# Gram and mixing matrices turned by two VectorE block transposes instead of trips through DRAM, with folds by chunk and mixing products in 32-row tiles

## The chip, the cores and the metric

The program runs on the 8 cores of one Trainium2 chip. Each core takes 8 of the 64 sequences and does the whole layer on them; no core reads another core's results. The metric is the device time of the slowest core in microseconds (us). The profiled core is the slowest one of its execution, core 6.

## The reference, cut to what matters

The layer is cross attention, then a gated delta rule (16 heads of 128), then a quantised feed-forward. The change lies in the delta rule, which the reference computes step by step over 32 tokens:

```
def step(S, inp):
    qt, kt, vt, gt, bt = inp
    S = S * jnp.exp(gt)[..., None]
    err = jnp.einsum('bhk,bhkv->bhv', kt, S)
    delta = bt[..., None] * (vt - err)
    S = S + kt[..., None] * delta[:, :, None, :]
    ot = jnp.einsum('bhk,bhkv->bhv', qt, S)
    return (S, ot)
...
gate = (hidden_states @ Wg + bg).reshape(B, T, H, DV)
y = o * jax.nn.silu(gate)
y = y * jax.lax.rsqrt(jnp.mean(y * y, -1, keepdims=True) + EPS) * norm_w
return y.reshape(B, T, H * DV) @ Wo
```

The kernel uses a closed form of it. For each of the 128 pairs of head and sequence of a core, decayed products of keys with keys and of keys with queries form a 32x64 Gram matrix. A triangular solve turns it into a 32x32 mixing matrix. The output of all 32 tokens is then that matrix times the 32x128 values.

## The kernel before, in words

Bass code with one hand-written instruction list per engine and semaphores between them; the order on an engine is the order of the code. The delta rule runs in steps `s` over 8 chunks `k` of two heads each, and the LAG constants say how many steps a piece of work on chunk `k` lies behind.

**Gram loop (steps 0 to 10).** TensorE projects queries and keys (`project_qk`), VectorE adds the convolution taps (`add_taps`) and multiplies the products by the decays (`decayed`), GpSimd adds halves (`add_halves`), and TensorE folds the partial sums onto 32 partitions (`sum_halves`). `gram_out` on ScalarE copies two folded chunks at a time. The fold leaves a Gram row on each partition (the token `s`), with the pairs along the free axis. The solve needs one pair on each partition. SyncE therefore writes every copy into `g_dram` and reads it back as `a_bh` (`load_grams`).

**Values and gates (steps 8 to 18).** `value(k)` projects on TensorE, ScalarE applies the fourth tap (L1423), VectorE the other three in six instructions (`convolve_values`, L1481), ScalarE the SILU (L1427), TensorE transposes (`transpose_values`) and ScalarE copies (`values_out`). `gate(k)` projects the gates and ScalarE applies SILU (L1433). `gate(2)` waits for the SILU of gate 0, `value(7)` stands behind it in TensorE's list, and gate 0's SILU stands on ScalarE behind the SILU of values 5.

**Solve.** A Python generator hands VectorE one step of the solve after each convolution instruction, from chunk `BESIDE_SOLVE` = 4 on; what is left runs alone after chunk 7. A step pair (L1031, L1035) multiplies and subtracts for one row `r` from 31 down to 1. Three instructions at L1044 write finished ranges of rows (`FINAL`) into `m_bh`.

**Mixing trip.** Each finished range goes from `m_bh` to `m_dram`, and from there in four pieces into `bd`, a matrix with the four 32x32 mixing matrices of a 128-row tile on its diagonal and zeros elsewhere (`place_mixing`). GpSimd clears `bd` ahead of the Gram loop.

**Output stage (steps 18 to 28).** TensorE first runs `WARM` = 26 matmuls whose result nobody reads, once two ranges are finished, and then waits for `bd`. For each chunk it does 16 matmuls of 64x64 (values times `bd`, L1334), ScalarE copies the result (L1441), GpSimd multiplies by the gate (L1140), ScalarE squares (L1394), TensorE sums the squares (`token_sums`, L1216) and projects with `wo2` (`output`, L1269), and VectorE adds into `x_sb` (L1513). Float32 matmuls show as two records each in the trace.

## Time and profile before

| What | us |
|---|---|
| Three timed runs | 383.2, 391.21, 391.25 |
| Profiled execution, time | 384.27 |
| Profiled execution, span of core 6 | 382.5 |
| Spans of all cores | 377.5 to 382.5 |
| Busy on core 6: TensorE, VectorE, ScalarE, GpSimd | 321.3, 253.6, 184.1, 188.6 |
| Delta rule on core 6, first transpose to last addition | 189.8 to 360.1 |
| First mixing product to last addition | 330.0 to 360.1 |

The time of the profiled execution is the span and 1.8 us around it. Shares of busy time are means over stages with different limits, so the stages have to be read one by one. Start times in the rows below count from the first instruction of core 6.

### The profile page before, as it was taken

Reading aid. Unit: us, or ns where it says so; the run is one execution under the profiler, and the core shown is the slowest. Engines: PE = TensorE matmul, PEld = TensorE weight load, DVE = VectorE, ACT = ScalarE, POOL = GpSimd, SP = SyncE. Lnnn points to the kernel's source line nnn. Section 1 sums busy time; section 2 is a strip of 40 time slices with the busy share of each in tenths; the row PEclk is TensorE's granted clock in tenths of the full one; section 3 lists DMA queues with packets and bytes.
Section 4 is the critical chain, followed back from the end, with each engine's and each line's share of the span. In section 5 each row is a group of like instructions: output and inputs, shape, how many; then the busy total and the mean of one; then the engine's idle time right before and its main releaser. Section 6 shows DMA issues by size and latency. Waiting matters only on the chain. (4 is left out here: it accounts for less than half of the span.)

```text
span 382.5 us, 7819 instructions; the slowest of 8 cores (377.5 to 382.5 us)
## 1 busy us (share of the span) xinstructions
PE 321.3 (84%) x2994; PEld 204.8 (54%) x2994; DVE 253.6 (66%) x622; ACT 184.1 (48%) x361; POOL 188.6 (49%) x274
## 2 busy tenths in 40 slices
PE   2999898998999997999997789887897678399555
PEld 1334673444564554646775656665766564278422
DVE  0655117495756679560379999999979798046875
ACT  1446665464777795353046444454254532134042
POOL 6587997587994766731206122234825000267401
PEclk9998898898999999999999699999999999769966
DMA  7999900070000000500004981110130003100000
GB/s 172 260 317 297 239 0 1 20 216 0 0 2 0 0 4 4 215 0 2 0 4 109 288 306 32 31 36 25 30 84 2 1 29 56 27 4 3 1 2 27
DMA packets 21582, 27.20 MB, mean 71 GB/s; under 512 B 10152, under 2 KB 18600, under 8 KB 19880
## 3 DMA queue, kind: packets, MB, share of 16 engines
q1 hardware_dynamic: 21016, 26.63, 24.6%
q8 instruction: 24, 0.39, 0.4%
q14 instruction: 14, 0.11, 0.1%
q10 hardware_dynamic: 528, 0.07, 0.1%
HBM read 24.64 MB, written 2.03 MB: 70 GB/s over the span
## 5 line engine op out<-in xcount | busy, mean ns | idle before, releaser
L433 PE MATMUL xa_wide<-xa_wk,xa_ctxT 128*128 128x512 f32 x128 | 65.8, 644 | 7.4 <-DMA xa_wk<-in_L_xattn_Wk 7.4
L523 ACT ACTIVATE xa_sq<-xa_wide 128x1024 f32<-128x1024 f32 (+1 forms) x38 | 38.9, 1022 | 29.7 <-PE xa_wide L433 26.4
L718 POOL TENSOR_TENSOR xa_rk<-xa_rk,top_minus_half 128x16 f32<-128x16 f32 x16 | 47.1, 2946 | 1.3
L995 POOL TENSOR_TENSOR da_pairs<-da_prod 128x256 f32<-128x256 f32 x32 | 22.6, 727 | 44.3 <-DVE da_prod L1503 44.2
L568 DVE TENSOR_REDUCE xa_ssk<-xa_sq 128x8 f32<-128x1024 f32 x32 | 38.7, 1212 | 6.5 <-ACT xa_sq L523 6.4
L433 PEld LDWEIGHTS xa_wide<-xa_wk,xa_ctxT 128*128 128x128 f32 x128 | 23.8, 204 | 29.3 <-issue 27.5
L1180 PE MATMUL da_banks<-da_xnT,da_wvg 128*128 128x256 f32 x128 | 30.5, 385 | 8.1 <-ACT dw_wq L1433 6.1
L1481 DVE SCALAR_TENSOR_TENSOR da_kq<-da_banks,dw_taps,da_kq 128x248 f32<-128x248 f32 (+2 forms) x96 | 37.0, 455 | 0.3 <-ACT da_kq L1376 0.3
L1140 POOL TENSOR_TENSOR da_pairs<-da_pairs,dw_wq 128x512 f32<-128x512 f32 x8 | 10.1, 1268 | 44.8 <-ACT da_pairs L1441 44.8
L1180 PEld LDWEIGHTS da_banks<-da_xnT,da_wvg 128*128 128x128 f32 x128 | 23.3, 190 | 13.1 <-ACT dw_wq L1433 5.8
L600 DVE CUSTOM_DVE_ANT_0 xa_ssb<-xa_scores,xa_rkb 128x257 f32<-128x257 f32 x32 | 13.6, 424 | 24.7 <-issue 18.6
L582 DVE COPY xa_rkb<-xa_knorm 128x257 f32<-128x257 f32 x32 | 13.1, 411 | 17.6 <-PE xa_knorm L447 17.6
L1401 ACT ACTIVATE da_kq<-da_kq 128x512 f32<-128x512 f32 x16 | 10.1, 629 | 28.9 <-DVE da_kq L1481 28.8
L1481 DVE SCALAR_TENSOR_TENSOR da_kx<-da_banks,dw_taps,da_kx 128x248 f32<-128x248 f32 (+2 forms) x48 | 20.2, 459 | 5.2 <-ACT da_kx L1423 5.2
L1205 PE MATMUL da_banks<-da_kq,da_kx 32*64 32x64 f32 x1024 | 20.3, 226 | 3.3 <-DVE da_prod L1503 1.6
L1503 DVE TENSOR_TENSOR da_prod<-da_banks,da_E 128x512 f32<-128x512 f32 x32 | 20.6, 678 | 1.3 <-PE da_banks L1205 0.7
L1205 PEld LDWEIGHTS da_banks<-da_kq,da_kx 32*64 32x64 f32 x1024 | 17.7, 138 | 6.2 <-issue 5.7
L457 PE MATMUL xa_scores<-xa_ctxT,xa_qp 128*128 128x257 f32 x64 | 19.8, 391 | 1.0 <-DVE xa_mx L600 0.9
L528 ACT ACTIVATE xa_probs<-xa_ssb,xa_mneg 128x257 f32<-128x257 f32 x32 | 16.4, 512 | 8.6 <-DVE xa_mneg L603 8.6
L1490 DVE TENSOR_TENSOR_SCAN da_E<-da_banks,dw_diag 128x512 f32<-128x512 f32 x16 | 19.5, 1216 | 0.2
L457 PEld LDWEIGHTS xa_scores<-xa_ctxT,xa_qp 128*128 128x128 f32 x64 | 11.4, 192 | 13.3 <-issue 10.3
L1180 PE MATMUL da_banks<-da_xnT,dw_wq 128*128 128x256 f32 x64 | 17.1, 413 | 0.6 <-DVE da_kq L1481 0.6
(274 smaller groups left out, 689.6 us busy)
## 6 DMA issues: line engine op xcount, KB each, us to landing
dw_wk<-in_L_xattn_Wq SPq DMA_DIRECT2D x1, 2048.0 KB, 14.7
xa_wo<-in_L_xattn_Wo SPq DMA_DIRECT2D x1, 2048.0 KB, 22.7
dw_wq<-in_L_attn_Wq SPq DMA_DIRECT2D x1, 2048.0 KB, 11.2
dw_wk<-in_L_attn_Wk SPq DMA_DIRECT2D x1, 2048.0 KB, 8.7
da_wo<-in_L_attn_Wo SPq DMA_DIRECT2D x1, 2048.0 KB, 12.5
da_wvg<-in_L_attn_Wv SPq DMA_DIRECT2D x1, 2048.0 KB, 19.4
da_wvg<-in_L_attn_Wg SPq DMA_DIRECT2D x1, 2048.0 KB, 20.8
dw_wk<-in_L_ffn_w_T SPq DMA_DIRECT2D x2, 704.0 KB, 7.8
```

The source lines that it names most:

```text
L433: mm = pe.matmul(out, ctxT[:, use[1], i * P:(i + 1) * P], wk[:, cols], start=True, stop=True)
L457: pe.matmul(scores[:, 0:S], qp[b // GB][:, b % GB, 4 * hg:4 * hg + 4, :].rearrange("c h t -> c (h t)"), ctxT[:, b, :], start=True, stop=Tr ...
L523: act.activation(sq[0:rows, n % 2, :], values, ACT.Square).then_inc(s_sq, 1)
L528: act.activation(probs[:, s % 2, :], ssb[:, s % 2, :], ACT.Exp, bias=mneg[:, s % 16:s % 16 + 1], accum_out=rsum[:, s % 16:s % 16 + 1]).the ...
L568: dve.tensor_reduce(dst[:, 8 * half:8 * half + 8], sq[0:rows, n % 2, :].rearrange("p (h d) -> p h d", d=DH), AX.X, ALU.add).then_inc(s_red, 1)
L718: pool.tensor_tensor(rk[:, at, :], rk[:, at, :], minus_half[:, 0:H], ALU.pow).then_inc(s_rk, 1)
L995: pool.tensor_tensor(pairs[:, k % 2, q, :], prod[:, q % 2, 0, :], prod[:, q % 2, 1, :], ALU.add).then_inc(s_half, 1)
L1180: mm = pe.matmul(banks[:, bank, two(h2)], weights[:, c, (2 * k + h2) * DH:(2 * k + h2 + 1) * DH], xnT[:, c, :], start=(c == 0), stop=(c == ...
L1205: mm = pe.matmul(banks[64 * g2:64 * g2 + 64, gram_bank(q, f), 2 * T * b:2 * T * b + 2 * T], kx[rows, k % 2, 4 * q + b, :, :].rearrange("p ...
L1481: dve.scalar_tensor_tensor(out=buf[:, bs, d:T], in0=src[:, bs, 0:T - d], scalar=taps[:, row + 3 - d, 2 * k + h2:2 * k + h2 + 1], in1=buf[: ...
L1490: dve.tensor_tensor_scan(E[:, k % 2, 2 * o:2 * o + 2, :, :].rearrange("p q f c -> p (q f c)"), banks[:, ABC, :], diag[:, :, :].rearrange(" ...
L1503: dve.tensor_tensor(prod[:, q % 2, :, :].rearrange("p f (b a t) -> p f b a t", a=2, t=T), banks[:, first:first + 2, 0:N].rearrange("p f (b ...
```

## The change: what it does

- The Gram matrices stay in SBUF. `sum_halves` folds one chunk with four matmuls of 256 columns, one for each sequence of a group of four, into four strips of 32 partitions; before there were two of 512 columns. `gram_out` copies every chunk into `g_sb`, which now holds all of them.
- One VectorE transpose of 32x32 blocks, 128x2048 in float32, turns `g_sb` into `a_bh`. It is the first step of the solve. It writes elements 64 apart and reads elements 64 apart.
- A second transpose, 128x1024, turns `m_bh` into `mixing`, after the last range is finished. It is the last step of the solve.
- The mixing product uses 32-row tiles: 32 matmuls of 32 rows, 64 columns of values and 32 columns of `mixing` for a chunk, where there were 16 of 64 rows and 64 columns. The results lie in four PSUM banks.
- `g_dram`, `m_dram`, `bd`, its clearing, and the 35 DMAs that use them go. The load of `beta` becomes four DMAs instead of one.
- `BESIDE_SOLVE` goes from 4 to 2, `WARM` from 26 to 14, the ranges in `FINAL` become rows 16 to 31, 4 to 15 and 0 to 3. The output projections use three PSUM banks in turn instead of four, and the first mixing product waits for all gates.

```diff
-    WARM = 26
+    WARM = 14
...
-    BESIDE_SOLVE = 4
+    BESIDE_SOLVE = 2
...
-    FINAL = ((T // 2, T), (T // 4, T // 2), (0, T // 4))
+    FINAL = ((T // 2, T), (4, T // 2), (0, 4))
...
-        return (PROJ, PROJ + 1, GRAM, GRAM + 1)[q]
+        return (PROJ, PROJ + 1, GRAM)[(4 * k + q) % 3]
...
-        dve.wait_ge(s_ar, 16 * LOADS)
+        dve.wait_ge(s_gev, K8)
+        dve.transpose(a_bh[:, :, :, :].rearrange("p s a t -> p (a t) s"),
+                      g_sb[:, :, :].rearrange("p n c -> p c n")).then_inc(s_turned, 1)
+        yield
+        dve.wait_ge(s_turned, 1)
...
+        dve.wait_ge(s_mix, len(FINAL))
+        dve.transpose(mixing[:, :, :].rearrange("p n t -> p t n"),
+                      m_bh.rearrange("p s t -> p t s")).then_inc(s_mixing, 1)
...
-            sp.dma_start(beta[:, :], bt[:, :]).then_inc(s_beta, 16)
+            for b4 in range(GB):
+                sp.dma_start(beta[T * b4:T * b4 + T, :],
+                             bt[:, :].rearrange("h (i j t) -> h i j t", i=2, j=GB)[:, :, b4, :]).then_inc(s_beta, 16)
...
-            def load_grams(e):
-                sp.wait_ge(s_gw[e], 16 * 4)
...
-            pool.memset(bd[:, :, :], 0.0).then_inc(s_cleared, 1)
...
-                for o8 in range(2):
-                    pe.wait_ge(s_half, 4 * k + 2 * o8 + 2)
...
-                    pe.matmul(banks[32 * j:32 * j + 32, GSUM, :], fold,
-                              pairs[:, k % 2, 2 * o8:2 * o8 + 2, :].rearrange("p q c -> p (q c)"),
-                              start=True, stop=True).then_inc(s_gsum, 1)
+                pe.wait_ge(s_half, 4 * k + 4)
+                wait(pe, s_gev, k)
+                for b4 in range(GB):
+                    mm = pe.matmul(banks[32 * b4:32 * b4 + 32, GSUM, 0:N], fold,
+                                   pairs[:, k % 2, :, 2 * T * b4:2 * T * b4 + 2 * T], start=True, stop=True)
+                mm.then_inc(s_gsum, 1)
...
-                        pe.wait_ge(s_bd, 16 * GB * len(FINAL))
+                        pe.wait_ge(s_mixing, 1)
                     pe.wait_ge(s_v, k + 1)
-                    pe.wait_ge(s_sg, 2)
+                    pe.wait_ge(s_sg, 2 * K8)
                     wait(pe, s_raw, k)
...
-                                mm = pe.matmul(banks[64 * h:64 * h + 64, OUT + r, 64 * t:64 * t + 64],
-                                               v_sb[half, k, t, 64 * h:64 * h + 64], bd[half, 4 * k + t, half],
-                                               start=True, stop=True)
+                    for x in range(2):
+                        for t in range(4):
+                            for b4 in range(GB):
+                                h, rows = (b4 + x) % 2, slice(T * b4, T * b4 + T)
+                                mm = pe.matmul(banks[64 * h:64 * h + 64, MIXED + b4, T * t:T * t + T],
+                                               v_sb[rows, k, t, 64 * h:64 * h + 64], mixing[rows, 4 * k + t, :],
+                                               start=True, stop=True)
```

How the instructions stand, at two places. The first is VectorE's list from the convolution of values 3 (before) and 2 (after), where the solve begins; `da_kx` is the convolved values, `da_acc` the factors, `da_a_bh` the Gram matrices. Before:

```order
L1481 SCALAR_TENSOR_TENSOR da_kx<-da_banks,dw_taps,da_kx 128x8x30 x2
L1481 SCALAR_TENSOR_TENSOR da_kx<-da_banks,dw_taps,da_kx 128x8x29 x2
L1481 SCALAR_TENSOR_TENSOR da_kx<-da_banks,dw_taps,da_kx 128x8x31
L1016 TENSOR_TENSOR da_acc<-da_a_bh,dw_eps 128x32
L1018 RECIPROCAL da_acc<-da_acc 128x32
L1020 TENSOR_TENSOR da_acc<-da_acc,da_beta 128x32
L1481 SCALAR_TENSOR_TENSOR da_kx<-da_banks,dw_taps,da_kx 128x8x31
L1024 TENSOR_TENSOR da_a_bh<-da_a_bh,da_acc 128x2048
```

The same engine after:

```order
L1448 SCALAR_TENSOR_TENSOR da_kx<-da_banks,dw_taps,da_kx 128x8x31
L1009 STREAM_TRANSPOSE da_a_bh<-da_g 128x64x32
L1448 SCALAR_TENSOR_TENSOR da_kx<-da_banks,dw_taps,da_kx 128x8x31
L1014 TENSOR_TENSOR da_acc<-da_a_bh,dw_eps 128x32
L1016 RECIPROCAL da_acc<-da_acc 128x32
L1018 TENSOR_TENSOR da_acc<-da_acc,da_beta 128x32
L1448 SCALAR_TENSOR_TENSOR da_kx<-da_banks,dw_taps,da_kx 128x8x30
L1022 TENSOR_TENSOR da_a_bh<-da_a_bh,da_acc 128x2048
```

The transpose and all steps behind it now stand beside the convolutions of values 2 to 7, where they stood beside 4 to 7; twelve more steps come ahead of the last convolution.

The second place is TensorE's list from the last gate projection into the output stage; `da_kq` is the values, `da_prod` the squares, `da_wo` the output weights. Before:

```order
L1180 MATMUL da_banks<-da_xnT,da_wvg 128x256 x4
L1324 MATMUL da_banks<-dw_diag,top_identb 128x512 x26
L1334 MATMUL da_banks<-da_bd,da_kq 64x64 x32
L1216 MATMUL da_banks<-top_one,da_prod 32x1 x16
L1334 MATMUL da_banks<-da_bd,da_kq 64x64 x16
L1216 MATMUL da_banks<-top_one,da_prod 32x1 x16
L1269 MATMUL da_banks<-da_wo,da_pairs 128x256 x4
```

The same engine after:

```order
L1155 MATMUL da_banks<-da_xnT,da_wvg 128x256 x4
L1297 MATMUL da_banks<-dw_diag,top_identb 128x512 x14
L1307 MATMUL da_banks<-da_mixing,da_kq 64x32 x64
L1191 MATMUL da_banks<-top_one,da_prod 32x1 x16
L1307 MATMUL da_banks<-da_mixing,da_kq 64x32 x32
L1191 MATMUL da_banks<-top_one,da_prod 32x1 x16
L1242 MATMUL da_banks<-da_wo,da_pairs 128x256 x4
```

The order is the same; twelve unread matmuls are gone, and each chunk's mixing product has 32 matmuls where it had 16.

## Rows read from the trace of the kernel before

**Rows 1.** Windows: stretch, length, busy us of PE, PEld, DVE, ACT, POOL, clock, DMA.
```profile
234.00:243.00 9.00, 8.37 (x192) 5.86 (x188) 8.96 (x18) 4.94 (x10) 2.82 (x4) 1.00 0.27 62
...
311.00:319.30 8.30, 5.90 (x28) 4.64 (x27) 7.72 (x20) 3.32 (x9) 0.00 (x0) 1.00 0.29 65
...
325.10:330.00 4.90, 0.04 (x2) 0.01 (x2) 0.00 (x0) 0.00 (x0) 0.00 (x0) 1.00 0.25 54
...
336.00:340.20 4.20, 4.20 (x43) 3.00 (x43) 1.61 (x4) 0.99 (x2) 2.42 (x3) 0.50 0.00 0
...
343.00:346.00 3.00, 3.00 (x74) 2.35 (x73) 2.03 (x7) 1.22 (x2) 2.33 (x4) 1.00 0.00 0
```

**Rows 2.** Timeline, last fold to second convolution: start, us, engine, line, operation.
```profile
278.47 2.03 PE L1226 MATMUL da_banks<-da_pairs,dw_diag 128*32 128x512 f32 x4
...
280.43 1.99 PE L1180 MATMUL da_banks<-da_xnT,da_wvg 128*128 128x256 f32 x8
...
282.52 0.84 ACT L1423 ACTIVATE da_kx<-da_banks,dw_taps 128x256 f32<-128x256 f32 x2 [1.40 <-PE da_banks L1180]
...
283.39 4.98 DVE L1481 SCALAR_TENSOR_TENSOR da_kx<-da_banks,dw_taps,da_kx 128x248 f32<-128x248 f32 x13 [1.54 <-ACT da_kx L1423]
```

**Rows 3.** Timeline of VectorE (DVE), the solve beside the convolutions and alone.
```profile
289.40 2.28 DVE L1024 TENSOR_TENSOR da_a_bh<-da_a_bh,da_acc 128x2048 f32<-128x2048 f32 x1
...
292.46 0.20 DVE L1035 TENSOR_TENSOR da_a_bh<-da_a_bh,dw_xn 128x31 f32<-128x31 f32 x1
...
297.31 0.31 DVE L1031 TENSOR_TENSOR dw_xn<-da_a_bh 128x156 f32<-128x156 f32 x1
297.54 0.47 DVE L1481 SCALAR_TENSOR_TENSOR da_kx<-da_banks,dw_taps,da_kx 128x248 f32<-128x248 f32 x1
...
303.42 0.48 DVE L1481 SCALAR_TENSOR_TENSOR da_kx<-da_banks,dw_taps,da_kx 128x248 f32<-128x248 f32 x1 [2.67 <-ACT da_kx L1423]
...
311.80 0.42 DVE L1031 TENSOR_TENSOR dw_xn<-da_a_bh 128x256 f32<-128x256 f32 x1
312.25 0.42 DVE L1035 TENSOR_TENSOR da_a_bh<-da_a_bh,dw_xn 128x256 f32<-128x256 f32 x1
...
324.03 0.19 DVE L1035 TENSOR_TENSOR da_a_bh<-da_a_bh,dw_xn 128x31 f32<-128x31 f32 x1
324.26 0.42 DVE L1044 TENSOR_TENSOR da_E<-da_a_bh,da_acc 128x256 f32<-128x256 f32 x1
```

**Rows 4.** Line L1638 on VectorE: count, ns min/median/max, first and last start, forms.
```profile
L1638 DVE TENSOR_SCALAR dw_wk<-dw_wk x2: 882/894/906, 142.7 to 148.9; 128x1408 f32<-128x1408 f32 x2
```

**Rows 5.** Timeline, first and last gate SILU, and the unread matmuls.
```profile
297.84 0.84 ACT L1433 ACTIVATE dw_wq<-da_banks,dw_taps 128x256 f32<-128x256 f32 x2
...
318.36 0.84 ACT L1433 ACTIVATE dw_wq<-da_banks,dw_taps 128x256 f32<-128x256 f32 x2 [1.35 <-PE da_banks L1180]
...
319.35 5.79 PE L1324 MATMUL da_banks<-dw_diag,top_identb 128*128 128x512 bf16 x26 [1.03 <-DVE da_E L1044]
```

**Rows 6.** Timeline of the output stage: mixing products, sums, projections, last additions.
```profile
329.99 0.71 PE L1334 MATMUL da_banks<-da_bd,da_kq 64*64 64x64 f32 x32 [4.86 <-DMA da_bd<-mixing]
...
331.49 1.13 PE L1334 MATMUL da_banks<-da_bd,da_kq 64*64 64x64 f32 x32 [0.78 <-ACT da_pairs L1441]
...
336.48 3.78 PE L1269 MATMUL da_banks<-da_wo,da_pairs 128*128 128x256 f32 x8
...
346.26 0.69 PE L1334 MATMUL da_banks<-da_bd,da_kq 64*64 64x64 f32 x32
...
346.88 0.43 PE L1216 MATMUL da_banks<-top_one,da_prod 128*32 128x1 f32 x32
...
356.58 3.50 DVE L1513 SCALAR_TENSOR_TENSOR top_x<-da_banks,da_rs,top_x 128x256 f32<-128x256 f32 x8 [0.43 <-PE da_banks L1269]
```

**Rows 7.** Timeline of the Gram loop: products in tiles of 32x64, and what follows.
```profile
245.79 1.16 PE L1205 MATMUL da_banks<-da_kq,da_kx 32*64 32x64 f32 x64
...
246.88 0.23 PEld L1174 LDWEIGHTS da_banks<-da_decay,dw_spread 72*128 72x128 bf16 x4
```

More of the change, by code:

```diff
@@ L865, in delta_attention @@
     K8 = H // 2
-    LOADS = 4
-    ROWS = P // LOADS
     SCALE = float(DH) ** -0.5
@@ L908, in delta_attention @@
     pairs = m.sb("pairs", [P, 2, 4, TB // 2])
-    g_sb = m.sb("g", [P, 2, TB])
+    g_sb = m.sb("g", [P, 4 * K8, 2 * T])
     a_bh = m.sb("a_bh", [P, T, 2, T])
     m_bh = E[:, 0, :, :, :].rearrange("p q f c -> p (q f c)").rearrange("p (s t) -> p s t", t=T)
-    bd = m.sb("bd", [P, H * NT, P])
+    mixing = m.sb("mixing", [P, 4 * K8, T])
     pick = E[0:2 * NG, 1, :, :, :].rearrange("p q f c -> p (q f c)")[:, 0:2 * NG * T]
@@ L935, in delta_attention @@
         m.sem(n) for n in ("abc", "E", "gram", "prod", "half", "gsum", "gev", "ssq"))
-    s_ar = m.sem("ar")
-    s_gw = [m.sem(f"gw{i}") for i in range(LOADS)]
-    s_mw = [m.sem(f"mw{i}") for i in range(3)]
+    s_turned = m.sem("turned")
     s_adram = [m.sem(f"adram{i}") for i in range(3)]
-    s_cleared = m.sem("cleared")
-    s_solve, s_mix, s_root, s_bd = (m.sem(n) for n in ("solve", "mix", "root", "bd"))
+    s_solve, s_mix, s_root, s_mixing = (m.sem(n) for n in ("solve", "mix", "root", "mixing"))
     s_pv, s_pg, s_tap3v, s_tapv, s_vs, s_vT, s_v, s_sg = (
@@ L991, in add_halves @@
     def add_halves(pool, k, q):
-        wait(pool, s_gsum, 2 * (k - 1) if k > 1 else 0)
+        wait(pool, s_gsum, k - 1 if k > 1 else 0)
         pool.wait_ge(s_prod, 4 * k + q + 1)
@@ L1052, in roots @@
         pool.wait_ge(s_root, 1)
-    def place_mixing(eng, i, groups):
-        first, end = FINAL[i]
-        for b4 in groups:
-            eng.dma_start(bd[T * b4 + first:T * b4 + end, :, T * b4:T * b4 + T],
-                          m_dram[b4:P:GB, first:end, :].rearrange("n s t -> s n t")).then_inc(s_bd, 16)
     with nc.Block() as block:
@@ L1078, in _ @@
                 sp.dma_start(wvg[:, j, :, :], w[name].rearrange("(k p) n -> p k n", p=P)).then_inc(s_wvg[j], 16)
-            def load_grams(e):
-                sp.wait_ge(s_gw[e], 16 * 4)
-                sp.dma_start(a_bh[ROWS * e:ROWS * e + ROWS, :, :, :].rearrange("p s a t -> p (s a t)"),
-                             g_dram[ROWS * e:ROWS * e + ROWS, :, :].rearrange("r s c -> r (s c)")).then_inc(s_ar, 16)
-            for e in range(LOADS):
-                sp.wait_ge(s_gev, e + 1)
-                for j in range(4):
-                    r = ROWS * e + B * j
-                    sp.dma_start(g_dram[r:r + B, :, :].rearrange("b s c -> s b c"),
-                                 g_sb[32 * j:32 * j + 32, e % 2, :].rearrange("s (b c) -> s b c", c=2 * T)).then_inc(s_gw[e], 16)
-                load_grams(e)
-            sp.wait_ge(s_cleared, 1)
-            for i, (first, end) in enumerate(FINAL):
-                sp.wait_ge(s_mix, i + 1)
-                sp.dma_start(m_dram[:, first:end, :].rearrange("r s t -> r (s t)"),
-                             m_bh[:, first:end, :].rearrange("r s t -> r (s t)")).then_inc(s_mw[i], 16)
-                sp.wait_ge(s_mw[i], 16)
-                place_mixing(sp, i, range(GB if i < len(FINAL) - 1 else 2))
         @block.gpsimd
@@ L1262, in output @@
             def output(k, q):
-                wait(pe, s_acc, 4 * k + q - 3)
+                wait(pe, s_acc, 4 * k + q - 2)
                 if k == 0 and q == 0:
@@ L1527, in _ @@
                         dve.wait_ge(s_iq, 1)
-                    dve.scalar_tensor_tensor(out=rs[:, k % 2, 0, :], in0=banks[:, GSUM, 4 * k:4 * k + 4],
+                    dve.scalar_tensor_tensor(out=rs[:, k % 2, 0, :], in0=banks[:, SSZ, 4 * k:4 * k + 4],
                                              scalar=SCALE * SCALE / DH, in1=iq[:, 4 * k:4 * k + 4],
```

32 lines of the change are left out of this document (9 added, 23 removed).

## The prediction

> **What bounds the kernel now.** I read the chain that ended last first; it only reaches back into the feed-forward stage, which starts right behind the last addition of the delta rule and which the change doesn't touch. So the question is how much earlier that addition ends than 360.08 us, where 8 additions of 3.50 us that start at 356.58 end [rows 6]. The windows then show four stages with different limits [rows 1]. In the Gram loop VectorE is busy 8.96 of 9.00 us: folds (TensorE), copies (ScalarE) and the clearing of `bd` (GpSimd) lie beside it, and so do the DMA issues. From 283.4 to 324.7 VectorE convolves and solves. From 325.1 to 330.0 only DMA works: the second trip. Behind it TensorE runs at half clock (0.50, the 1.2 GHz level) until about 340 and from 343 at 1.00 and without a gap, 3.00 of 3.00 us.
>
> **The first trip was hidden.** VectorE goes from convolution 2 into the solve without idle: 13 instructions in 4.98 us from 283.39, then solve steps [rows 2, 3]. Taking that trip away gains nothing. What replaces it does cost: a transpose of 2048 elements on the engine that sets the pace. No row shows a transpose. The nearest are a 128x2048 product of float32 in 2.28 us and, below it, an operation with one source, 1408 elements in 0.89 us, which makes about 1.25 us for 2048 [rows 3, 4]. I take 2.28 us for the first transpose, since it is the slower of the two rows, and at the same rate (0.42 us for 256) 1.22 us for the second. The ends are 1.25 and 0.72 below; above I double the taken values, 4.5 and 2.4, since nothing in the trace bounds them.
>
> **The fold** ran as two matmuls of 512 columns, 2.03 us for both when they run one behind the other, about 1.0 each. Four of 256 columns, each in a column strip of its own as those two were, should run side by side in about 0.5. Projection 2 of the values waits for it (280.43), and convolution 2 for that [rows 2]. Convolution 2 starts 0.45 us earlier, at 282.95. Were the four to run in turn, it would start where it does now or some 0.5 later; the copies by chunk are short and fall where ScalarE waits.
>
> **The gates' chain, which becomes late.** Gate 0's SILU (297.84) stands behind the SILU of values 5, so behind convolution 5. The steps of the solve that now stand beside convolutions 2 and 3 push convolution 5 back: the transpose, 2.2, and eleven steps of 135 to 220 elements. A step beside a convolution costs its duration less 0.08 us (0.31 long, the next instruction 0.23 behind it), and these last 0.35 on average: 11 x 0.265 = 2.9. With the fold's gain the shift is 2.2 + 2.9 - 0.45 = 4.7 us. The gates behind it go on at their own pace, so the last gate SILU moves from 318.36 to 323.05, and the last gate projection ends at 323.0 on TensorE. Then come 14 unread matmuls, 5.79 x 14/26 = 3.1 us [rows 5]: the first mixing product can start at 326.1. The new wait for all gates holds TensorE no longer than that, since the last SILU ends at 323.9; only mixing and what follows stand behind it.
>
> **The solve's chain** ends now at 324.68, with L1044. It starts 0.45 earlier, gains 2.2 of transpose, and has twelve steps more beside convolutions; alone a step costs its duration and 0.03 (0.42 in a spacing of 0.45), so each saves some 0.12, together 1.5. VectorE's wait of 2.67 us ahead of convolution 7 [rows 3] stays at about 2.3, because that wait hangs on gate 0's SILU and projection 7, which are late too. Sum: 324.68 - 0.45 + 2.2 - 1.5 - 0.35 = 324.6, and with the second transpose 325.9. So both chains end at 326, 3.9 us ahead of the 329.99 of before [rows 6], where a trip of 5.3 us (324.68 to 329.99) went away. Three more DMA issues for `beta` stand ahead of the decay parts in SyncE's list, where SyncE waits for GpSimd anyway; they and the zeroing that goes lie beside VectorE's work, and without that cover would be worth about 1 us each way.
>
> **The output stage** lasts 30.1 us from the first mixing product. Two terms change it. First the clock: TensorE has nothing to do for 4.9 us ahead of it and is granted 0.50 then; in the change the unread matmuls end where mixing starts, and a stretch with TensorE busy 5.90 of 8.30 us kept 1.00 [rows 1]. The projections of chunk 0 took 3.78 us there, against 1.99 for the same number of matmuls of that shape, and one mixing product 1.13 against 0.69 [rows 2, 6]: 2.2 us on the path come back. Second the mixing product: 16 matmuls (32 records) take 0.62 us from 346.26 to 346.88. Now there are 32, or 64 records. The nearest row is the Gram product, also 64 records of 32 rows by 64 columns, in the same rotation through four tiles: 1.09 us from 245.79 to 246.88 [rows 6, 7]. That is 0.47 us more for a chunk. Chunks 1 and 2 hide theirs behind GpSimd's gate products while the stage fills; the other six stand on the path, since TensorE has no gap: +2.8 us. Bounds: the lightest matmuls of the stage, 32 records in 0.43, would make 0.8 for 64 (six times 0.3 less, -1.7 us); no gain from halving at all, or 0.62, is -2.8; above, four tiles that take turns make about 2.2 for a chunk.
>
> On this the Trainium skill (TensorEngine Tiling (Array Packing), Instruction Overhead) speaks against the change: each matmul has an overhead of about 60 cycles, so a tiling factor should not be taken from a dimension that is already small. An estimate from that page is 32 x 60 cycles at 2.4 GHz = 0.8 us for a chunk against 0.4, with which the sum below would come to 380.6.
>
> **Sum.** -3.9 (start of mixing) - 2.2 (clock) + 2.8 (mixing) = -3.3 us. Against the profiled execution, 384.27, that is **381.0 us**. The median shown is 391.2; of the three runs one lies at 383.2, near the profiled one, and two 1.8% above it. The forecast stands on the footing of the lower ones; on that of the median it would be 387.9.
>
> **Rivals.**
> 1. *Strided transposes at half rate.* The first transpose reads and writes elements 256 bytes apart. At two cycles an element the gates' chain ends 2.2 later and the solve's 3.3: mixing starts at 329.2, and the time is 384.1. Against it: a subtraction over 31 elements that lie 256 bytes apart takes 0.20 us, over 31 neighbours 0.19 [rows 3], at most 0.3 ns an element. For it: no row has a long strided operation. Chance 0.13. The Trainium skill (SBUF — State Buffer, Door 1: The DMA port swizzle) has the rule behind this one: SBUF lines have 16 bytes, and an access that crosses into a new line pays a penalty. By that rule every element would pay; the rows of the trace don't bear it out so far.
> 2. *The clock falls all the same,* since the stage's start leaves TensorE gaps. Then 2.2 us don't come back and two mixing products at half clock cost twice, another 2.2: 385.4. For it: the granted clock was 0.50 in that very place. Against it: there it came behind 4.9 idle us. Chance 0.09.
> 3. *Slower than before: the 32-row tiles don't overlap.* If the four row strips take turns, 64 records cost 2.2 us, so 1.1 more than I take for six or seven chunks: 388. It decides from 1.64 us a chunk on, where the 3.3 us are used up. Against it: the Gram product shows the same tiles at 1.09; for it: its moving operand is 64 columns wide and not 32, and its results go to two banks and not four. Chance 0.06.
> 4. *Cheaper mixing:* 32 moving columns in place of 64 bring a chunk to 0.62 to 0.8: 378.2 to 379.3. Records of either shape come 0.017 to 0.019 us apart [rows 6, 7], which speaks against it. Chance 0.17.
>
> **How the numbers follow.** The forecast (379.5 to 382.5) has 0.55, and the rivals 0.13, 0.09, 0.06 and 0.17. The range goes from 377.8 (cheap mixing with transposes somewhat under 2.28) to 388.0, which takes in rivals 1 to 3 and the forecast on the median's footing. About 2% is what a measurement of this kernel can tell from no change: below 376.6 only cheap mixing, fast transposes and a shorter gates' chain together would lead, 0.09; above 391.9 only rival 3 with rival 2, 0.03; 0.88 between.
>
> **What would show it right or wrong.** In the profile of the changed kernel: two transposes on VectorE of about 2.3 and 1.2 us; the last gate SILU near 323 and the first mixing product near 326 with no DMA wait; a granted clock of 1.00 between 326 and 340; 64 mixing records in 1.1 us and some 3.4 us between the mixing products of neighbouring chunks (2.9 now). A Gram loop that is no longer bound by VectorE, a mixing start past 329, or 0.50 in the output stage would make the prediction wrong.

## The result, and the profile after

The changed kernel is slower by 1.1 to 2.0%: its runs take 388.6 to 393.0 us (median 388.86) against 382.9 to 391.25 (median 387.2) of the kernel before, and the ratio is 1.015, with a 95% interval of 1.011 to 1.020. The ratio compares fast runs alone and leaves out the two of the kernel before at 391.2, which lie 2.2% above the fastest of that kernel. The profiled execution takes 388.6 us with a span of 386.8 on core 7, the slowest, where 384.27 and 382.5 stood before; it lies just above the upper end of the range, 388.0, and 7.6 us above the forecast. The feed-forward stage behind the last addition is unchanged: 386.8 - 364.4 = 22.4 us, as 382.5 - 360.1.

The loss lies in the delta rule of every core. The table divides it at three rows of each core's timeline: the first projection of queries (189.7 us on core 7; the expectations call it the first key projection), the first instruction of convolution 2, the first mixing product, and the end of the last addition. Means of eight cores in us, and the extremes of the sum; the forecast is the row of before with the forecast's differences:

| | to convolution 2 | on to the mixing | output stage | sum |
|---|---|---|---|---|
| before | 89.7 | 46.6 | 30.2 | 166.6 (165.8 to 167.6) |
| changed | 92.8 | 46.3 | 32.6 | 171.7 (168.8 to 174.9) |
| forecast | 89.3 | 43.2 | 30.8 | 163.3 |

Every part came out above its forecast. The first answers to [rows 2]: the end of the Gram loop on core 7 (start, us, engine, line; in brackets the idle time ahead and what ended it). L1199 is the fold, L1180 the Gram product of chunk 7, L1155 a projection of values, L1393 the fourth tap, L1335 the copy of a folded chunk, L1448 a convolution.

```profile
270.51 0.64 PE L1199 MATMUL da_banks<-da_pairs,dw_diag 128*32 128x256 f32 x8
...
274.19 0.33 PE L1180 MATMUL da_banks<-da_kq,da_kx 32*64 32x64 f32 x5 [1.70 <-issue]
...
274.45 3.68 PE L1155 MATMUL da_banks<-da_xnT,da_wvg 128*128 128x256 f32 x8
...
278.23 0.84 ACT L1393 ACTIVATE da_kx<-da_banks,dw_taps 128x256 f32<-128x256 f32 x2 [9.22 <-PE da_banks L1155]
...
279.47 0.37 ACT L1335 COPY da_g<-da_banks 128x256 f32<-128x256 f32 x1
...
279.99 0.64 PE L1199 MATMUL da_banks<-da_pairs,dw_diag 128*32 128x256 f32 x8 [1.86 <-ACT da_g L1335]
...
280.56 3.08 PE L1155 MATMUL da_banks<-da_xnT,da_wvg 128*128 128x256 f32 x8
...
284.61 0.48 DVE L1448 SCALAR_TENSOR_TENSOR da_kx<-da_banks,dw_taps,da_kx 128x248 f32<-128x248 f32 x1 [3.17 <-ACT da_kx L1393]
```

Read it backwards. The last fold (279.99) waits 1.86 us, and on each of the eight cores the same 1.86, for the copy of chunk 6 (279.47), whose fold was done by 271.2. That copy stands on ScalarE behind the fourth tap of values 1 (278.23, after 9.22 us of waiting), and so behind the projection of values 1. Before, one copy took two chunks, and the last fold waited for none. Values 2 and convolution 2 follow the fold.

The same rows show a second loss. The projections of values 1 and 2 take 3.68 and 3.08 us, against 1.99 before [rows 2]: the granted clock is 0.50 in a part of both. Ahead of values 1 TensorE stops for 1.70 us inside the Gram product, and no wait that the profile shows ends there ("issue"). Five of the eight cores (0, 3, 4, 5, 7) have half clock in one of these two projections or in both, and no core of the kernel before has. On those five, convolution 2 comes at 93.9 us on the mean and the sum is 173.2; on the other three, 90.9 and 169.1. So about half of the 5.1 us that the mean loses goes with these cores' clock.

The second part answers to [rows 3, 5]: transposes, last gate and mixing on core 7.

```profile
285.00 4.28 DVE L1009 STREAM_TRANSPOSE da_a_bh<-da_g 128x2048 f32<-128x2048 f32 x1
...
290.64 2.28 DVE L1022 TENSOR_TENSOR da_a_bh<-da_a_bh,da_acc 128x2048 f32<-128x2048 f32 x1
...
295.54 1.09 PE L1232 MATMUL da_banks<-top_ident,da_kx 128*128 128x128 f32 x4 [6.98 <-ACT da_kq L1331]
...
306.07 0.84 ACT L1403 ACTIVATE dw_wq<-da_banks,dw_taps 128x256 f32<-128x256 f32 x2
...
326.39 3.18 PE L1297 MATMUL da_banks<-dw_diag,top_identb 128*128 128x512 bf16 x14
326.59 0.84 ACT L1403 ACTIVATE dw_wq<-da_banks,dw_taps 128x256 f32<-128x256 f32 x2 [1.36 <-PE da_banks L1155]
...
327.98 0.29 DVE L1042 TENSOR_TENSOR da_E<-da_a_bh,da_acc 128x128 f32<-128x128 f32 x1
328.31 2.02 DVE L1046 STREAM_TRANSPOSE da_mixing<-da_E 128x1024 f32<-128x1024 f32 x1
330.38 1.01 PE L1307 MATMUL da_banks<-da_mixing,da_kq 32*64 32x32 f32 x64 [0.80 <-DVE da_mixing L1046]
```

The transposes take 4.28 and 2.02 us, not 2.28 and 1.22. While VectorE turns and scales the Gram matrices between the instructions of convolution 2, TensorE has nothing to do: it waits 6.98 us for values 2 (295.54). The mixing now waits for VectorE and no longer for a DMA, but starts at 330.38, not at 326.1.

The third part answers to [rows 6] and the windows to [rows 1] (stretch, length, busy us of PE, PEld, DVE, ACT, POOL, clock, DMA), all on core 7.

```profile
332.15 1.41 PE L1307 MATMUL da_banks<-da_mixing,da_kq 32*64 32x32 f32 x64 [0.77 <-ACT da_pairs L1408]
...
334.69 1.93 PE L1307 MATMUL da_banks<-da_mixing,da_kq 32*64 32x32 f32 x64
...
337.14 3.78 PE L1242 MATMUL da_banks<-da_wo,da_pairs 128*128 128x256 f32 x8
...
346.40 1.01 PE L1307 MATMUL da_banks<-da_mixing,da_kq 32*64 32x32 f32 x64
...
347.34 0.43 PE L1191 MATMUL da_banks<-top_one,da_prod 128*32 128x1 f32 x32
```

```profile
234.00:243.00 9.00, 7.51 (x192) 5.69 (x190) 8.96 (x19) 4.83 (x10) 2.83 (x4) 1.00 0.01 4
...
270.00:279.00 9.00, 6.43 (x140) 4.81 (x140) 4.37 (x11) 0.78 (x3) 4.94 (x7) 0.81 0.01 3
...
326.00:331.00 5.00, 4.20 (x70) 2.15 (x70) 4.02 (x10) 0.84 (x2) 0.00 (x0) 1.00 0.00 0
331.00:345.00 14.00, 12.68 (x332) 10.68 (x321) 2.93 (x9) 4.69 (x8) 7.61 (x7) 0.55 0.02 4
```

A mixing product holds its place for 0.94 us at full clock (346.40 to 347.34), and neighbouring chunks come 3.22 us apart, 0.31 more than before. The granted clock is 1.00 up to 331 and falls all the same: the projections of chunk 0 take 3.78 us, to the hundredth what they took before. On cores 0, 3 and 7 it falls in the second product and stays at 0.50 for 13.7 us, and the stage takes 34.0 us; on the other five it falls 2.9 to 6.3 us into the stage, for 3.4 to 6.9 us, and the stage takes 31.7. In the Gram loop VectorE is the bound as before, 8.96 of 9.00 us, but it has only 4.37 of 9.00 us to do between 270 and 279, where it waits for the fourth tap of values 1.

### The profile page after: what moved, and what is told of

Its sections match the earlier page's. It is cut to its first block and busy times, and to the rows that moved or that the text cites. A ratio compares the mean times of both kernels' runs of the same rounds, so it can differ in the third digit from the quotient of the medians.

```text
span 386.8 us, 8345 instructions; the slowest of 8 cores (381.6 to 386.8 us)
## 1 busy us (share of the span) xinstructions
PE 320.4 (83%) x3270; PEld 211.0 (55%) x3270; DVE 257.9 (67%) x624; ACT 184.4 (48%) x365; POOL 185.2 (48%) x273
## 5 line engine op out<-in xcount | busy, mean ns | idle before, releaser
L433 PE MATMUL xa_wide<-xa_wk,xa_ctxT 128*128 128x512 f32 x128 | 64.1, 629 | 7.3 <-DMA xa_wk<-in_L_xattn_Wk 7.0
L523 ACT ACTIVATE xa_sq<-xa_wide 128x1024 f32<-128x1024 f32 (+1 forms) x38 | 38.8, 1024 | 29.1 <-PE xa_wide L433 25.3
L1155 PE MATMUL da_banks<-da_xnT,da_wvg 128*128 128x256 f32 x128 | 35.8, 435 | 6.8 <-ACT dw_wq L1403 6.8
L433 PEld LDWEIGHTS xa_wide<-xa_wk,xa_ctxT 128*128 128x128 f32 x128 | 23.1, 198 | 27.9 <-issue 25.9
L1448 DVE SCALAR_TENSOR_TENSOR da_kq<-da_banks,dw_taps,da_kq 128x248 f32<-128x248 f32 (+2 forms) x96 | 37.0, 456 | 0.3 <-ACT da_kq L1346 0.3
L1155 PEld LDWEIGHTS da_banks<-da_xnT,da_wvg 128*128 128x128 f32 x128 | 26.9, 219 | 12.4 <-ACT dw_wq L1403 5.8
L1448 DVE SCALAR_TENSOR_TENSOR da_kx<-da_banks,dw_taps,da_kx 128x248 f32<-128x248 f32 (+2 forms) x48 | 21.3, 462 | 9.0 <-ACT da_kx L1393 9.0
L1180 PE MATMUL da_banks<-da_kq,da_kx 32*64 32x64 f32 x1024 | 21.1, 231 | 3.7 <-issue 3.1
L1180 PEld LDWEIGHTS da_banks<-da_kq,da_kx 32*64 32x64 f32 x1024 | 18.4, 143 | 6.9 <-issue 6.7
L1155 PE MATMUL da_banks<-da_xnT,dw_wq 128*128 128x256 f32 x64 | 17.6, 422 | 2.2 <-DVE da_kq L1448 2.2
L1242 PE MATMUL da_banks<-da_wo,da_pairs 128*128 128x256 f32 x64 | 19.1, 453 | 0.0
```

Source lines behind the costliest of these rows:

```text
L433: mm = pe.matmul(out, ctxT[:, use[1], i * P:(i + 1) * P], wk[:, cols], start=True, stop=True)
L523: act.activation(sq[0:rows, n % 2, :], values, ACT.Square).then_inc(s_sq, 1)
L1155: mm = pe.matmul(banks[:, bank, two(h2)], weights[:, c, (2 * k + h2) * DH:(2 * k + h2 + 1) * DH], xnT[:, c, :], start=(c == 0), stop=(c == ...
L1180: mm = pe.matmul(banks[64 * g2:64 * g2 + 64, gram_bank(q, f), 2 * T * b:2 * T * b + 2 * T], kx[rows, k % 2, 4 * q + b, :, :].rearrange("p ...
L1242: pe.matmul(banks[:, y_bank(k, q), 0:D], zT[:, k % 4, q * P:(q + 1) * P], wo2[:, 2 * k + q // 2, :], start=True, stop=True).then_inc(s_y, 1)
L1448: dve.scalar_tensor_tensor(out=buf[:, bs, d:T], in0=src[:, bs, 0:T - d], scalar=taps[:, row + 3 - d, 2 * k + h2:2 * k + h2 + 1], in1=buf[: ...
```

## The experiments

In the traces of this section some cores were granted 0.81 of the clock through much of the delta rule (0.81 between 300 and 320 us on core 0 of e12). Stage times are therefore given for the cores that were granted 1.00 but for stretches at 0.50, called cores with full clock here, unless all cores are named. Ratios stand against the kernel before on the same chip. Means of those cores (their number in brackets), in us from the first projection of queries:

| kernel (cores) | to the mixing | output stage | sum | ratio (95%) |
|---|---|---|---|---|
| before (8) | 136.4 | 30.2 | 166.6 | 1 |
| changed, again: e12 (2), e13 (2) | 137.1, 139.3 | 31.5, 33.2 | 168.6, 172.5 | 1.010 (1.007 to 1.014), 1.016 (1.012 to 1.020) |
| e14 copy alone (2) | 135.8 | 31.9 | 167.7 | 1.012 (1.007 to 1.016) |
| e4 unread matmuls (2) | 137.1 | 30.7 | 167.8 | |
| e7 dense (1) | 134.5 | 32.0 | 166.5 | 1.015 (1.012 to 1.018) |
| e8 all edits (2) | 134.9 | 33.9 | 168.8 | 1.000 (0.997 to 1.003) |
| e15 all three (6) | 134.0 | 30.8 | 164.8 | 1.003 (0.998 to 1.007) |
| e10 second half alone (2) | 136.1 | 31.0 | 167.1 | 1.003 (1.001 to 1.006) |
| e16 before, 34 unread (6) | 136.4 | 30.1 | 166.5 | 0.998 (0.994 to 1.003) |
| e11 before, 34 and inside (4) | 136.7 | 28.6 | 165.2 | 0.994 (0.992 to 0.997) |
| e9 before, 46 and inside (2) | 136.4 | 27.9 | 164.3 | |

**The theory:** three losses of their own, the late copy, the strides of the transposes, and a clock that follows TensorE's gaps inside the output stage. **The rivals:** stops of TensorE in the Gram loop that no wait explains; a transpose of float32 that takes as long in any layout; a gain that the next wait takes back.

### The late copy: e1, e13, e14

```
                 for k in sums(s):
-                    gram_out(k)
+                    if k < K8 - 2:
+                        gram_out(k)
...
                 for k in now(LAG_TAP3V):
+                    if k == 1:
+                        gram_out(K8 - 2)
```

> The changed kernel with one edit: ScalarE copies the folded chunk 6 before it takes the fourth tap of values 1, and not behind it. Theory 1 (the fold of chunk 7 waits for that copy, which waits for values 1): the 1.86 us in which TensorE stands ahead of the last fold go or fall under 0.6; convolution 2 starts 1.0 to 1.9 us earlier against the first key projection (92.8 us on the mean of the eight cores in the changed kernel), the mixing product as much earlier, and the ratio to the kernel before comes down from 1.015 to 1.010 to 1.012. Theory 2 (the end of the Gram loop is late because TensorE's products stop for 0.4 to 1.9 us in two places without any wait that the profile shows, and because of half-clock stretches): the fold starts earlier, but values 2 and convolution 2 stay where they are within 0.4 us, and the ratio stays at 1.015.

Convolution 2 came at 89.1 to 90.2 us on all eight cores, 89.7 on the mean: the whole 3.1 us are back, more than theory 1 asked. Not all of it is the edit's: convolution 1, which the edit can't reach, also came 1.1 us earlier here (86.7 us for 87.8 in the changed kernel). The times, 390.8 to 407.9 us against 387.6 to 407.8, gave no ratio, so the edit was measured again beside the unchanged kernel:

> The changed kernel as it is, beside the next three on one chip. Every theory: 1.010 to 1.018 of the kernel before.

> The changed kernel with the copy of chunk 6 ahead of the fourth tap of values 1, alone. Theory 1 (the late copy is a loss of its own that reaches the end): convolution 2 at 89 to 90.5 us behind the first key projection on every core where the changed kernel has 90 to 95, and a ratio 0.004 to 0.008 below the one of the changed kernel beside it. Theory 2 (what convolution 2 wins is given back ahead of the mixing product): convolution 2 earlier as said, but the mixing product no more than 0.5 us earlier, and the ratio within 0.002 of the changed kernel's.

Convolution 2: 92.9 us on the mean of e13, 90.2 in e14, with convolution 1 at 87.3 in both (two cores of e14, with half clock in the projections of values, have 91.7 and 92.3, so "every core" was too much). The mixing product follows, 141.5 to 138.9 on the mean of all cores, and the ratio falls from 1.016 to 1.0115, theory 1, though the intervals overlap. The price without the clock is read from the cores without half clock in the projections of values 1 and 2: 90.9 us on three of the changed kernel, 88.9 on three of e14 (0, 1, 6), so 2.0 us, near the wait of 1.86. And none of the sixteen cores of e1 and e14 has half clock in the projection of values 2, where ten of sixteen have in the changed kernel's profile and in e13. The end of the Gram loop on core 0 of e14:

```profile
270.93 0.64 PE L1199 MATMUL da_banks<-da_pairs,dw_diag 128*32 128x256 f32 x8
...
271.64 0.37 ACT L1335 COPY da_g<-da_banks 128x256 f32<-128x256 f32 x1 [1.89 <-PE da_banks L1199]
...
274.48 1.99 PE L1155 MATMUL da_banks<-da_xnT,da_wvg 128*128 128x256 f32 x8
...
276.51 0.64 PE L1199 MATMUL da_banks<-da_pairs,dw_diag 128*32 128x256 f32 x8
```

The copy stands right behind its fold, and the last fold stands 0.04 us behind values 1. TensorE's stop inside the products is still there (1.31 us ahead of 274.22 on this core), so here it was not what held convolution 2.

### The price of the transposes: e2, e7

The edit of e2 adds instructions behind the last addition; that of e7 turns the layouts. The main lines of both:

```
+            for n in (64, 32):
+                for src in (False, True):
+                    for dst in (False, True):
+                        price(dve.transpose(blocks32(a_flat, n, dst), blocks32(g_flat, n, src)))
...
```

```
-        dve.transpose(a_bh[:, :, :, :].rearrange("p s a t -> p (a t) s"),
-                      g_sb[:, :, :].rearrange("p n c -> p c n")).then_inc(s_turned, 1)
+        dve.transpose(a_bh[:, :, :, :].rearrange("p a t s -> p (a t) s"), g_sb[:, :, :]).then_inc(s_turned, 1)
```

> The changed kernel with a row of 16 VectorE instructions added behind the last addition of the delta rule, whose results nobody reads: transposes of 32x32 blocks of 2048 and of 1024 float32 elements, with the source and the target each dense or with the elements of a block 256 (128) bytes apart, four copies of 2048 elements in the same four layouts, and dense transposes of 512, 256, 128 and 64 elements. Theory 1 (strides set the price): 2048 elements take about 2.2 us dense on both sides, and 4.3 only where an element stands alone, and the copies show the same. Theory 2 (float32 transposes cost two cycles an element whatever the layout): 4.2 to 4.3 us in all four layouts, 2.0 to 2.2 for 1024, while the copies take 2.2 to 2.3 in all four. The time of the whole is some 50 us longer by the added row and says nothing.

The rows of e2 on core 0: transposes of 2048 elements with source and target dense, target strided, source strided, both strided; then copies in the same order.

```profile
368.22 2.30 DVE L1557 STREAM_TRANSPOSE da_a_bh<-da_g 128x2048 f32<-128x2048 f32 x1
370.56 3.63 DVE L1557 STREAM_TRANSPOSE da_a_bh<-da_g 128x2048 f32<-128x2048 f32 x1
374.22 3.62 DVE L1557 STREAM_TRANSPOSE da_a_bh<-da_g 128x2048 f32<-128x2048 f32 x1
377.88 4.13 DVE L1557 STREAM_TRANSPOSE da_a_bh<-da_g 128x2048 f32<-128x2048 f32 x1
...
389.23 1.23 DVE L1560 COPY da_a_bh<-da_g 128x2048 f32<-128x2048 f32 x1
390.49 1.90 DVE L1560 COPY da_a_bh<-da_g 128x2048 f32<-128x2048 f32 x1
392.42 1.90 DVE L1560 COPY da_a_bh<-da_g 128x2048 f32<-128x2048 f32 x1
394.36 2.21 DVE L1560 COPY da_a_bh<-da_g 128x2048 f32<-128x2048 f32 x1
```

Dense, a transpose takes 2.30 us, near the 2.28 that the prediction took; one strided side costs 1.3 us more, both 1.8, and copies pay as well (1.23 to 2.21). For 1024 elements: 1.25, 1.91, 1.91, 1.99. Theory 1, though one strided side already costs most of what two cost. This agrees with the Trainium skill (SBUF — State Buffer, Door 1: The DMA port swizzle), by which an access that crosses into a new 16-byte line pays a penalty.

> The changed kernel with the layouts turned so that both transposes read and write neighbouring elements: ScalarE writes the folded Gram matrices with a pair every 128 bytes, the solve works on columns in place of rows, and the mixing matmuls read their 32 columns 128 bytes apart. Theory 1 (the price of the transposes lies in the strides, and both chains pay it): 2.3 and 1.25 us for the transposes in place of 4.28 and 2.02, the first mixing product 2.7 us earlier against convolution 2 (43.6 us in place of 46.3), ratio 1.007 to 1.010. Theory 2 (the strides only move): ScalarE's copies take over 0.6 us in place of 0.37 or the mixing product over 1.3 us in place of 1.01 at full clock, and the ratio stays at 1.013 to 1.018.

Both came true. The transposes take 2.30 and 1.25 us and the mixing comes 43.1 us behind convolution 2 on the core with full clock (core 5). But ScalarE's strided copy takes 0.60 us, and the last fold waits longer for it (2.09 us, not 1.86); convolution 2 is at 93.5 on the mean of all cores. The ratio gains nothing: the slower copy stands in the very chain that was late. e15, below, tests that. The rows are those of core 5.

```profile
295.50 0.59 ACT L1334 COPY da_g<-da_banks 128x256 f32<-128x256 f32 x1
296.23 0.64 PE L1198 MATMUL da_banks<-da_pairs,dw_diag 128*32 128x256 f32 x8 [2.09 <-ACT da_g L1334]
```

### The clock in the output stage: e4, e9, e16, e11

```
+            def unread(n):
+                for _ in range(n):
+                    pe.matmul(banks[:, PROJ + 1, :], identb[:, :],
+                              diag[:, 0:BB // 2, :].rearrange("p b t -> p (b t)").bitcast(BF16), start=True, stop=True)
...
                     mm.then_inc(s_o, 1)
+                    if k < 3:
+                        unread(4)
```

> The changed kernel with four unread matmuls of 0.22 us behind each of the first three mixing products, where TensorE waits for ScalarE. Theory 1 (the half clock at the start of the output stage comes from TensorE's gaps between those products): the granted clock stays at 1.00 from the first mixing product on, the stage takes 30 us instead of 31.3 to 34.1, and the ratio falls to 1.005 to 1.011. Theory 2 (the clock falls for what TensorE did ahead of the mixing, or whatever is done): 0.50 for 5 to 9 us in the stage as without them, the unread matmuls cost up to 1 us there, ratio 1.014 to 1.019.

On the two cores with full clock the stage takes 30.3 and 31.0 us. Windows of ten us from one us behind the first mixing product, e4 on core 6, then e16 (below) on core 4:

```profile
327.90:337.90 10.00, 9.20 (x308) 6.74 (x311) 2.27 (x7) 4.01 (x7) 5.93 (x6) 1.00 0.02 5
```

```profile
326.20:336.20 10.00, 7.58 (x190) 6.16 (x189) 2.25 (x6) 3.44 (x7) 5.73 (x5) 0.56 0.01 2
```

Theory 1: 1.00 all through. These runs gave no ratio either.

The kernel before gets the same lines, and `WARM = 46` for `WARM = 26` (e9), or `WARM = 34` (e11); e16 has `WARM = 34` and none inside.

> The kernel before, with 46 in place of 26 unread matmuls ahead of the first mixing product, so that TensorE works through the trip through DRAM, and four unread matmuls behind each of the first three mixing products. Theory 1 (TensorE's gaps there are what the half clock in the output stage follows, also here): granted clock 1.00 in the first 10 us of the stage, 30.2 us become 28.0, ratio 0.993 to 0.996; what the change was to win by a shorter wait can then be had without it. Theory 2 (the clock falls there whatever TensorE does, or the unread matmuls delay the first product): the stage keeps 30 us or more, ratio 0.999 to 1.006.

On the two cores with full clock the stage takes 27.9 us, as theory 1 said, and the clock stays at 1.00. On the six others, the 46 unread matmuls last up to 12.3 us and hold the first mixing product back: it comes 50.5 to 51.8 us behind convolution 2, where such cores of e16 have 48.6. The runs, 387.2 to 387.8 us, are no faster than those of the kernel before (from 385.4).

> The kernel before with 34 in place of 26 unread matmuls ahead of the first mixing product and none in the stage. Theory 1 (the clock falls for the wait for the second trip through DRAM alone): the stage keeps 1.00 and takes 28.0 to 28.7 us as with both sets, ratio 0.993 to 0.996. Theory 2 (the gaps between the first mixing products are enough to bring it down): 0.50 in the stage for some 5 to 9 us, 29.5 us or more, ratio 0.998 to 1.003.

> The kernel before with 34 in place of 26 unread matmuls ahead of the first mixing product (46 held it back where the clock was lower) and four behind each of the first three mixing products. Theory 1 (TensorE's gaps there are what the half clock follows): output stage 28 us in place of 30.2, nothing else moves, ratio 0.993 to 0.996. Theory 2 (34 end too early, the clock falls in the rest of the DMA's wait): output stage 29.5 us or more, ratio 0.998 or more.

The first mixing products of e16 on core 4:

```profile
325.18 1.13 PE L1334 MATMUL da_banks<-da_bd,da_kq 64*64 64x64 f32 x32 [2.76 <-DMA da_bd<-mixing]
327.10 1.13 PE L1334 MATMUL da_banks<-da_bd,da_kq 64*64 64x64 f32 x32 [0.80 <-ACT da_pairs L1441]
```

With 2.76 us without work ahead of the mixing, where it was 4.86, the first product already runs at half clock (1.13 us), and the stage takes 30.1 us: a shorter gap ahead is no help. (On cores 2 and 3 the clock falls inside the first product or right behind it, 0.69 and 0.82 us; the stage takes 30.4 and 30.1.) With the matmuls inside as well (e11) the clock is back sooner (a mean of 0.84 from 326 to 336 on core 4) and the stage takes 28.6. And the changed kernel, with a gap of only 0.80 ahead, starts at full clock and loses it in the second product. So the clock held only where both were short or filled, the wait ahead and the gaps between the first products (e4, e9, and e15 below); e8 below shows that this is not always enough. e11 is faster than both kernels; than the one before by 0.6%.

### Other orders: e3, e5, e12, e8

> The changed kernel with BESIDE_SOLVE back at 4: the transpose and the first steps of the solve stand beside convolution 4 and not 2. Theory 1 (durations and order alone decide): the solve's chain then ends 1.9 us later, because fewer of its steps lie beside convolutions, the gates' chain 3.1 us earlier; mixing starts 1.9 us later against convolution 2 (46.3 us on the mean of the cores in the changed kernel becomes 48.2), ratio 1.020. Theory 2 (the 7 us gap that the transpose and the factors tear into TensorE's work ahead of the values' transposes costs a half-clock stretch on the path): no gap over 3 us and granted clock 1.00 there, mixing starts at most 1 us later or earlier, ratio 1.010 to 1.016.

The edit is `-    BESIDE_SOLVE = 2`, `+    BESIDE_SOLVE = 4`. Neither theory: on the cores with the fullest clock (4 and 5) the mixing comes 50.4 us behind convolution 2. The transpose now tears its gap into TensorE's work beside convolution 4, the solve ends some 3.3 us later, and TensorE idles 4.47 us ahead of the unread matmuls, which then run at half clock (14 in 5.86 us on core 4) and hold the mixing. No ratio.

> The changed kernel with two edits at once: the copy of chunk 6 ahead of the fourth tap of values 1, and four unread matmuls behind each of the first three mixing products. On the mean of the cores the kernel before takes 89.8 us from the first key projection to convolution 2, 46.6 from there to the first mixing product and 30.2 from there to the last addition; the changed kernel 92.8, 46.3 and 32.6. Theory 1 (the late copy and the half clock of the output stage are two of the three losses, and they add): 89.7, 46.3 and 30.3 to 31.0, ratio to the kernel before 0.998 to 1.003. Theory 2 (what is won at one place is lost at the next wait or clock step): at most half of it arrives, ratio 1.006 or more.

> The changed kernel as it is, as the yardstick on this chip for the runs beside it. Theory 1 (what it loses lies in its own order and strides): ratio to the kernel before 1.011 to 1.020 here too, convolution 2 some 91 to 95 us behind the first key projection, 0.50 of the clock in the output stage. Theory 2 (it was one chip's clock): ratio under 1.008.

e5 (the edits of e1 and e4) came out at 1.010 (1.007 to 1.013), and e12, on the same chip but not side by side, at 1.010. No core of e5 had full clock. Its stages say theory 1 (convolution 2 at 89.9; the sum 173.0 us where cores of e12 with the lower clock have 176.3), its ratio theory 2; I count it as undecided.

> All edits together: the copy of chunk 6 first, dense transposes, the first transpose ahead of convolution 2 and not behind its first instruction, and the unread matmuls in the output stage. Theory 1 (three separate losses that add): 89.7 us to the transpose or convolution 2, about 43.3 to the mixing product, 30.3 to 31.0 for the output stage, so 3 us less than the kernel before; ratio 0.990 to 0.995. Theory 2 (one of the waits takes the place of what goes): ratio 0.998 or more.

```
             def convolve_values(k):
+                if k == BESIDE_SOLVE:
+                    next(solving)
```

e8 has 1.000 (0.997 to 1.003), theory 2 by its number, though 1% below the changed kernel; on its two cores with full clock the stage still takes 32.6 and 35.3 us, with half clock inside it. There the clock falls 1.2 and 1.3 us behind a stop of TensorE that no wait explains (0.75 us on core 7, 1.54 on core 6), although the gaps are filled; on core 7 of e15 a stop of 1.26 us stays without such a fall. The transpose ahead of convolution 2 brought nothing that e15 lacks:

> The changed kernel with three edits: the copy first, dense transposes, and the unread matmuls in the output stage (the first transpose stands where the change has it). Theory 1 (the dense transposes did not gain alone because the longer copies, 0.60 for 0.37 us, stood in the late chain of copy and fold; with the copy moved they gain 2.7 us): first mixing product 4.5 to 6 us earlier behind the first key projection than in the changed kernel, ratio 0.997 to 1.003. Theory 2 (the gates' chain and the clock hold the mixing where it is): no more than 2.5 us earlier, ratio 1.005 or more.

Its edits are those of e1, e4 and e7.

On six cores with full clock the mixing comes at 134.0 us, 5.3 earlier than in e13, and the stage takes 30.8: 164.8 us, 1.8 less than the kernel before. The ratio, 1.003 (0.998 to 1.007), lies clear of e13's 1.016 (1.012 to 1.020) and is set by two cores with the lower clock. Theory 1: behind convolution 2 the mixing now comes after 44.4 us, where e14 with the same copy and strided transposes has 46.9.

> One half of the change alone, with what the other runs showed: the kernel before with its folds of two chunks, its first trip through DRAM (read back by 16 smaller loads, in the order of pairs that the block transpose needs) and BESIDE_SOLVE = 4, but with the second transpose in place of the second trip (source and target dense), the mixing product in 32-row tiles, 26 unread matmuls that start with the first finished range, and four behind each of the first three mixing products. Theory 1 (the first trip was hidden and its replacement is what costs; the second trip was on the path and its replacement gains): 89.8 us to convolution 2 as in the kernel before, the first mixing product 4.1 us earlier (42.5 us behind convolution 2, not 46.6), output stage 30.3 us at a granted clock of 1.00; ratio 0.987 to 0.991. Theory 2 (the gain of a shorter second wait is given back by the wait for all gates, by the smaller loads or by the clock): mixing starts less than 2 us earlier or the stage takes 32 us, ratio 0.996 or more.

```
-                sp.dma_start(a_bh[ROWS * e:ROWS * e + ROWS, :, :, :].rearrange("p s a t -> p (s a t)"),
-                             g_dram[ROWS * e:ROWS * e + ROWS, :, :].rearrange("r s c -> r (s c)")).then_inc(s_ar, 16)
+                for b4 in range(GB):
+                    r = T * b4 + B * e
+                    sp.dma_start(a_bh[r:r + B, :, :, :].rearrange("p s a t -> p (s a t)"),
+                                 g_dram[ROWS * e + b4:ROWS * e + ROWS:GB, :, :].rearrange("r s c -> r (s c)")).then_inc(s_ar, 16)
...
+        dve.wait_ge(s_mix, len(FINAL))
+        dve.transpose(mixing[:, :, :], m_bh).then_inc(s_mixing, 1)
```

Theory 2, and in one point worse than feared. On core 7 VectorE waits for the first trip:

```profile
286.74 0.21 DVE L1014 TENSOR_TENSOR da_acc<-da_a_bh,dw_eps 128x32 f32<-128x32 f32 x1 [2.21 <-DMA da_a_bh<-gram]
...
324.23 0.38 DVE L1042 TENSOR_TENSOR da_E<-da_a_bh,da_acc 128x128 f32<-128x128 f32 x1
324.64 1.25 DVE L1046 STREAM_TRANSPOSE da_mixing<-da_E 128x1024 f32<-128x1024 f32 x1
```

Read back by four loads of 8 partitions in place of one of 32, the trip is no longer hidden: issued from 281.0 to 282.7, the last four end at 286.7. In the kernel before, the last load took 3.0 us and landed at 287.34, 0.9 us before VectorE read it (288.28). The trip there was hidden by no more than that, and these loads take 5.7 us from the first issue. Writing `m_bh` strided also costs (0.38 us for 128 elements against 0.29). The second transpose alone stays untested without these two.

## Why the prediction was wrong

**First trip, right but for the price.** It was hidden, by 0.9 us, and its replacement sat on the path. The step that failed is "I take 2.28 us for the first transpose": it measured 4.28, and the second 2.02 for 1.22. This is rival 1, which I gave 0.13 because short strided subtractions showed no penalty; e2 shows one on 2048 elements even for a copy. The size is 2.0 + 0.8 us.

**Fold and convolution 2, wrong in the mechanism.** The last fold itself did become shorter (0.64 us for 2.03). The gain of 0.45 us does not follow from the working: 2.03 less 0.5 would be 1.5. The failed sentence is "the copies by chunk are short and fall where ScalarE waits". They do, and ScalarE waits there for values 1; the fold's new wait for the previous copy inherits it. Convolution 2 came 3.1 us later instead of 0.45 earlier. Of that the wait for the copy is 2.0 us, and about 1.9 on the mean go with the half clock in the projections of values 1 and 2, which the prediction had at nothing; without both it would come 0.8 us earlier than before. With the copy moved, e14's two cores with full clock have 88.9, near the forecast 89.3.

**Gates and solve, right apart from the transpose.** From convolution 2 to the last gate's SILU I forecast 323.05 - 282.95 = 40.1 us; it took 326.59 - 284.61 = 42.0. To the end of the solve 41.65; 43.66. Both are about 2.0 off, the transpose.

**Output stage, half wrong.** The mixing product was slightly oversized, 0.94 us against 1.09, and overlaps as the Gram product does: rivals 3 and 4 are out. The estimate from the Trainium skill (TensorEngine Tiling (Array Packing), Instruction Overhead), 0.8 us, lies nearly as far below as mine above. The failed step is "2.2 us on the path come back", because "the unread matmuls end where mixing starts": rival 2, at 0.09, was true, and by the mechanism that it names. They do end there, and the first product runs at full clock; the gaps inside the stage were left (0.77 us ahead of the second product), and e4, which fills them, holds 1.00. The prediction's own rows allowed it: the wait of 4.9 us stands at 1.00 [rows 1], and the first product behind it takes 0.71 us, as at full clock [rows 6]; only the second takes 1.13. With the clock held, the stage takes 30.7 us in the changed kernel (e4) and 27.9 in the one before (e9). That difference is the forecast's 2.8, but partly by luck: a chunk costs 0.31 us more and not 0.47, which makes 1.9 for six, and the rest includes stops of TensorE inside the product of chunk 2 (0.29 and 0.56 us on the two cores).

The sum, against the forecast on the means of the cores: 3.5 us in the Gram loop's end, 3.1 up to the mixing, 1.8 in the stage, together 8.4 (171.7 - 163.3).

**Open:** TensorE's stops of 0.3 to 1.9 us inside the products of chunk 7, for nothing that the profile shows, are new at that place. Behind them convolution 1 comes 1.9 us later than before (87.8 for 85.9), on cores 3, 4 and 7 with half clock in the projection of values 1 (3.26 to 3.68 us for 1.99). With the copy moved, that does not always reach convolution 2 (89.7 in e1, as before), but cores 2 and 7 of e14 have 92.3 and 91.7. No run takes the stops away, so what causes them and what they cost is unknown, and that they bring the half clock is not shown.

## What to carry to other kernels

When a buffer is handed over twice as often, look at what stands ahead of the hand-over in the other engine's list, not at how short it is. Price a strided operation from a long strided one, or bound it by double. And judge the clock of a stage by the gaps inside it as well as by the idle time ahead of it.
